# Graph convolutions on one core: waits taken from tables in POOL's and PE's loops, and the node scaling of the first one moved beside its last groups

## The edit

It makes two tables in the setup block, `freed` (for each half the steps after which its ring slots are free) and `fetch` (for each group the half that holds its last edge tile). POOL loads its count for `s_used` from `freed` and waits with it. SP waits for every half in turn and raises one semaphore (`s_c`) by one for each, and PE waits on that one for the half that `fetch` names, in every group. The block L714 is gone: in the first convolution DVE runs the three scaling operations behind the additions of groups 98 to 103, on 9, 8, 8, 8, 8 and 8 node tiles, and ACT stores them.

```diff
+                    v.memset(freed[:, 0:HALF_RING - 1], 0)...
+                    v.tensor_copy(freed[:, HALF_RING - 1:HALVES], krow[:, 0:(HALVES - HALF_RING + 1) * 8].rearrange(
+                        "p (h s) -> p h s", s=8)[:, :, 0])...
                     v.memset(big[:, NT * HID:(NT + GROUP - 1) * HID], 0.0)...
                     v.tensor_scalar(past[:], slot[:], 911.0, None, ALU.mult)...
+                    v.tensor_scalar(fetch[:], slot[:].rearrange("p (q s) -> p q s", s=GROUP)[:, :, GROUP - 1], 3, None,
+                                    ALU.arith_shift_right)...
...
                     @b.gpsimd
                     def _(g):
+                        freed_to = g.alloc_register(f"freed{conv}")
+                        freed_at = g.alloc_register(f"freed_at{conv}")
                         for p in range(HALVES):
                             if p >= HALF_RING:
-                                g.wait_ge(s_used.sem, s_used.base + min(8 * (p - HALF_RING) + 7 + NT, STEPS))
+                                g.load([freed_to], freed[0:1, p:p + 1])
+                                g.reg_alu(freed_at, freed_to, 0, ALU.max)
+                                g.wait_ge(s_used.sem, s_used.base + g.snap(freed_at, min_val=0, max_val=STEPS))
+                                g.nop(nofuse=True)
...
+                    @b.sync
+                    def _(sp):
+                        for p in range(HALVES):
+                            sp.wait_ge(s_row[p % HALF_RING].sem, s_row[p % HALF_RING].base + 128 * (p // HALF_RING + 1))
+                            sp.sem_inc(s_c.sem, 1)
+
+                    def ended_by(q):
+                        return 0 if q < HALVES else min(GROUP * q + GROUP - ETP + 1, NT)
                     if conv == 0:
                         @b.scalar
                         def _(a):
...
                             a.wait_ge(s_same.sem, s_same.base + 16 * HEADS)
+                            rows_of = t_gcn[1].rearrange("(n p) f -> p n f", p=P)
+                            for q in range(HALVES, 2 * TURNS):
+                                n = slice(ended_by(q - 1), ended_by(q))
+                                a.wait_ge(s_d.sem, s_d.base + q - HALVES + 1)
+                                a.dma_start(rows_of[:, n, :], acc[:, n, :]).then_inc(s_out.sem, 16)
+                            a.wait_ge(s_out.sem, s_out.base + 16 * (2 * TURNS - HALVES))
                     @b.tensor
                     def _(t):
                         for q in range(2 * TURNS):
...
+                            t.load([half_of], fetch[0:1, q:q + 1])
+                            t.reg_alu(half_at, half_of, 0, ALU.max)
+                            landed = t.snap(half_at, min_val=0, max_val=HALVES - 1)
...
                             t.wait_ge(s_hot.sem, s_hot.base + q + 1)
-                            if q < HALVES:
-                                t.wait_ge(s_row[q % HALF_RING].sem, s_row[q % HALF_RING].base + 128 * (q // HALF_RING + 1))
+                            t.wait_ge(s_c.sem, s_c.base + landed + 1)
...
                     @b.vector
                     def _(v):
                             v.tensor_tensor(nodes_at, nodes_at, sums(q), ALU.add).then_inc(s_added.sem, 1)
+                            if conv == 0 and q >= HALVES:
+                                n = slice(ended_by(q - 1), ended_by(q))
+                                wide = [P, n.stop - n.start, HID]
+                                dv = dinv[:, n].unsqueeze(2).to_broadcast(wide)
+                                v.wait_ge(s_added.sem, s_added.base + q + 1)
+                                v.tensor_tensor(acc[:, n, :], acc[:, n, :], dv, ALU.mult).then_inc(s_a.sem, 1)
+                                v.wait_ge(s_a.sem, s_a.base + q - HALVES + 1)
+                                v.tensor_tensor(acc[:, n, :], acc[:, n, :], b1[:].unsqueeze(1).to_broadcast(wide), ALU.add).then_inc(s_b.sem, 1)
+                                v.wait_ge(s_b.sem, s_b.base + q - HALVES + 1)
+                                v.scalar_tensor_tensor(acc[:, n, :], acc[:, n, :], 0.0, dv, ALU.max, ALU.mult).then_inc(s_d.sem, 1)
...
                 if conv == 0:
-                    with nc.Block() as b:
-                        @b.vector
-                        ... the three operations for each of seven chunks (L726, L729, L732)
-                        @b.sync
-                        ... a store for each chunk (L740) and the wait for all of them
```

More of the change, by code:

```diff
@@ L205, in gnn_ffn_kernel @@
         zero_row = sb("zero_row", [1, 512], BF16, gcn_rows)
+        fetch = sb("fetch", [1, PSTEPS // GROUP], I32, gcn_rows)
+        freed = sb("freed", [1, HALVES], I32, gcn_rows)
         w1 = sb("w1", [P, KD, HID], F32, gcn_rows)
@@ L337, in _ @@
                     v.memset(zero_row[:], 0.0).then_inc(c.sem, c.up())
+                    v.memset(freed[:, 0:HALF_RING - 1], 0).then_inc(c.sem, c.up())
+                    v.tensor_copy(freed[:, HALF_RING - 1:HALVES], krow[:, 0:(HALVES - HALF_RING + 1) * 8].rearrange(
+                        "p (h s) -> p h s", s=8)[:, :, 0]).then_inc(c.sem, c.up())
                     v.memset(big[:, NT * HID:(NT + GROUP - 1) * HID], 0.0).then_inc(c.sem, c.up())
@@ L340, in _ @@
                     v.tensor_scalar(past[:], slot[:], 911.0, None, ALU.mult).then_inc(c.sem, c.up())
+                    v.tensor_scalar(fetch[:], slot[:].rearrange("p (q s) -> p q s", s=GROUP)[:, :, GROUP - 1], 3, None,
+                                    ALU.arith_shift_right).then_inc(c.sem, c.up())
                     by_group = nrow[:].rearrange("p (q s) -> p q s", s=GROUP)
@@ L668, in _ @@
                         past_of = [t.alloc_register(f"past{conv}_{j}") for j in range(8)]
+                        half_of = t.alloc_register(f"half{conv}")
+                        half_at = t.alloc_register(f"half_at{conv}")
                         for q in range(2 * TURNS):
@@ L711, in gnn_ffn_kernel @@
                     s_row[h].after(128 * len(range(h, HALVES, HALF_RING)))
+                s_c.after(HALVES)
                 if conv == 0:
-                    with nc.Block() as b:
-                        @b.vector
[L716 to L732, removed]
-                        @b.sync
[L735 to L744, removed]
+                    for k in (s_a, s_b, s_d):
+                        k.after(2 * TURNS - HALVES)
+                    s_out.after(16 * (2 * TURNS - HALVES))
         gcn_rows.close()
```

## The program it belongs to

```python
edge_index = jnp.stack([src, dst])                      # 100000 edges, dst sorted, 6250 nodes
def gcn_conv(x, W, b, src, dst, num_nodes):
    h = x @ W
    ... s, d = src and dst with one loop per node added; deg = count of d
    dinv = jnp.where(deg > 0, jax.lax.rsqrt(deg), 0.0)
    msg = h[s] * (dinv[s] * dinv[d])[:, None]
    return jax.ops.segment_sum(msg, d, num_segments=num_nodes) + b
x = gcn_conv(layernorm(x), W1, b1, ...)   # 256 -> 128 columns
x = jax.nn.relu(x)
x = gcn_conv(x, W2, b2, ...)              # 128 -> 256 columns
dst = minimum((6250 * uniform(100000) ** 2).astype(int32), 99999), then sorted
```

## Where the time went without the edit

| | us |
|---|---|
| median of three runs | 4687.03 (4684.02 to 4688.88) |
| the profiled execution | 4687.02 |
| its span | 4685.2 |
| POOL busy | 2607.7 (56%) |
| PE busy | 2944.8 (63%) |
| DVE busy | 2124.8 (45%) |
| mean granted TensorE clock | 0.744 |

### Its profile

One profiled execution on the slowest core, in us unless ns is written; L12 is line 12 of the kernel. 1 busy time (PEld: TensorE's weight loads), 2 busy tenths in 40 slices (PEclk: granted clock), 3 DMA queues, 4 the chain that ended last, 5 costly groups with the idle time before them and its releaser, 6 DMA issues. The chain is left out here.

```text
span 4685.2 us, 48041 instructions
## 1 busy us (share of the span) xinstructions
PE 2944.8 (63%) x13048; PEld 2229.0 (48%) x13048; DVE 2124.8 (45%) x3783; ACT 769.9 (16%) x1807; POOL 2607.7 (56%) x2735
## 2 busy tenths in 40 slices
PE   2444444444344444444538989967888777867998
PEld 1333333333233333333437744446666666646665
DVE  7522222222422222222645344447777777864344
ACT  1200000000000000000324422223333333314222
POOL 3577777777477777776350042137777777742000
PEclk9766555556655555566659999978888888875999
DMA  3422222222222222221323355444444444430000
GB/s 93 91 53 53 53 53 53 53 53 53 56 53 53 53 53 53 53 53 45 103 92 118 108 173 197 170 156 139 139 139 138 135 139 138 140 120 21 16 16 24
DMA packets 200949, 409.95 MB, mean 87 GB/s; under 512 B 51843, under 2 KB 125203, under 8 KB 193780
## 3 DMA queue, kind: packets, MB, share of 16 engines
q0 software_dynamic: 102144, 246.72, 19.4%
q1 hardware_dynamic: 91252, 156.35, 9.6%
q10 hardware_dynamic: 7296, 3.70, 0.6%
HBM read 305.82 MB, written 104.44 MB: 88 GB/s over the span
## 5 line engine op out<-in xcount | busy, mean ns | idle before, releaser
L654 POOL DMA_INDIRECT ring<-t_gcn,idx x1568 | 1492.0, 952 | 564.8 <-issue 477.3
L682 PE MATMUL psum<-ring,big 128*128 x3328 | 754.5, 418 | 1095.9 <-DMA ring<-t_gcn,idx 1095.9
L682 PEld LDWEIGHTS psum<-ring,big 128*128 128x128 f32 x3328 | 702.2, 321 | 1242.4 <-issue 1242.4
L1521 POOL DMA_INDIRECT xs_ring<-t_msg,idx x832 | 798.9, 960 | 380.4 <-issue 253.1
L703 DVE TENSOR_TENSOR big<-big,psum 128x1024 f32 x208 | 254.0, 1221 | 1523.0 <-PE psum L682 1522.3
L1644 PE MATMUL psum<-xs_ring,a_hot 128*128 128x264 f32 x1456 | 406.8, 439 | 0.0
L1644 PEld LDWEIGHTS psum<-xs_ring,a_hot 128*128 128x128 f32 x1456 | 330.1, 227 | 74.7
L847 ACT ACTIVATE m_xa<-big,dinv 128x128 f32<-128x128 f32 x49 | 19.5, 401 | 2066.4 <-PEq L641 2066.4
L1409 PE MATMUL psum<-big,a_xnt 128*128 128x512 f32 x784 | 355.2, 596 | 0.5 <-ACT a_xnt L1381 0.5
L1314 POOL DMA_INDIRECT a_back<-t_y,m_addr x98 | 98.0, 1000 | 438.8 <-POOLq L1118 279.8
L430 DVE TENSOR_TENSOR big<-dloc,psum 128x1024 f32<-128x1024 f32 x208 | 252.3, 1214 | 11.3 <-PEq L609 7.2
(11 more groups left out here) (402 smaller groups left out, 4254.0 us busy)
## 6 DMA issues: line engine op xcount, KB each, us to landing
t_msg<-a_rows SPq DMA_DIRECT2D x49, 1056.0 KB, 3.9
a_near<-t_near SPq DMA_DIRECT2D x52, 512.0 KB, 4.3
ring<-t_gcn,idx POOLq DMA_INDIRECT x1568, 2.5
m_xin<-t_tok SPq DMA_DIRECT2D x105, 128.0 KB, 2.1
t_y<-m_yb SPq DMA_DIRECT2D x105, 128.0 KB, 2.0
xs_ring<-t_msg,idx POOLq DMA_INDIRECT x832
xs_ring<-in_x SPq DMA_DIRECT2D x7, 896.0 KB, 11.2
t_gcn<-big SPq DMA_DIRECT2D x14, 448.0 KB, 3.3
```

Of the source, the lines that this page charges most:

```text
L654: g.indirect_dma_start(out=ring[:, p % HALF_RING * 8 + j, :], out_offset=None, in_=t_gcn[conv], in_offset=bass.IndirectOffsetOnAxis(ap=idx ...
L682: m = t.matmul(sums(q)[:, to[j], :], hot[q % 2][:, j, :], ring[:, at[j], :], start=False, stop=j == 7, skip_group_check=True)
L1521: g.indirect_dma_start(out=ring[:, slot, :, :].rearrange("p h c -> p (h c)"), out_offset=None, in_=t_msg, in_offset=bass.IndirectOffsetOnA ...
```

## Forecast, written ahead of the run

POOL's issue of gathers was taken to bound both convolutions, so only what stands behind the last gather could go. 33.9 + 18.1 - 0.2 = 51.8 us less gave 4635.2 us, range 4629 to 4662.

## Measured

Faster: a run takes 1.1% less time than it did.

The changed kernel takes 4633.97 us (median of four runs, 4633.07 to 4634.88) against 4686.49 us of the kernel before on the same chip: ratio 0.9889, 95% interval 0.9878 to 0.9901, 52.5 us less. The forecast was 4635.2, 51.8 less. The profiled execution has a span of 4631.3 us, 53.9 less than before.

What follows compares the result with a forecast made beforehand.

Steps and rivals of the forecast that it cites:

- Six groups of seven go in front of the last half: End of each convolution: of seven groups formerly behind half 97, only group 103 stays behind it.
- Second convolution, 18.1 us: End of second convolution: next stage starts 18.1 us earlier, with POOL's drain ending the block (18.9 if it did not).
- First convolution, 33.9 us: End of first convolution: POOL gathers again sooner, a gain of 36.9 us minus d.
- d: Last groups of first convolution: POOL's delay from scaling operations holding gathers, 0.75 us a burst, 3.0 us; bounds 0 and 14.6.
- C: Tails of the convolutions: they shrink less than computed, through clock, DVE or store; 4640 to 4645 us, chance 0.06.
- D: Group waits: no effect, groups still wait for their own half because of wrong tables; chance 0.01.
- POOL's new instructions at nothing: POOL's queue, 178 halves: about 0.41 us each, costed at nothing because read about 14 us ahead; 73 us if uncovered.
- The setup, 0.2 us: Setup block: the third of DVE's new operations stands on its chain and costs 0.2 us.

Runs made afterwards that it cites:

- the tables alone: Changed kernel with the tables for PE and POOL kept, but scaling and stores back in their own block as in the kernel before: 4649.26 us, ratio 0.9924.
- the shortened group 103: Changed kernel with seven of the eight matmuls of group 103 in the second convolution left out: 4632.25 us, a single run.
- the added bursts of 1024 columns: Changed kernel with three more dependent two-SBUF-input DVE operations behind the additions of groups 10 to 89 of the second convolution: 4661.81 us, a single run.
- the kernel with 782: Changed kernel with b2, dinv and b1 read from PSUM, group 101's store held, and two padding gathers per convolution left out: 4616.85 us, ratio 0.9853.

## Afterwards

### Why the prediction was right

- **The bound is POOL's issue, and only what stands behind the last gather can go.** The stretch from first to last gather is 977.4 us before and 977.5 after in the second convolution. In the first it is 990.0 and 990.9: 1.45 us of new holds, less the 0.7 us by which the one old hold was shorter.
- **Six groups of seven go in front of the last half.** Shown by the timeline after; the tables alone are worth 35.8 us.
- **Second convolution, 18.1 us.** From 28.58 to 10.40 us behind the last gather's start: 18.18. That POOL's drain takes over from DVE, by about 1 us, is shown by the shortened group 103.
- **First convolution, 33.9 us.** The gap went from 54.7 to 18.6 us, 36.2 less, and the last gather came 1.0 us later against the span's start: 35.15 in all. From PE's start to the next gather the sum said 3.90 + 1.22 + 3.78 + 4.65 = 13.55; measured 13.19, where the store and barrier took 4.28 and the rest 8.91.
- **d, the hold of the gathers: mis-sized.** The mechanism was right: three operations with two SBUF inputs a burst, the gather held from 0.12 us after its start to the operation's end. The size was 3.0 us; the four bursts cost 0.69, 0.22, 0.31 and 0.23 us, 1.45 in all. Here is that of group 98, the longest, in the changed kernel:

```profile
1140.00 1.36 DVE L740 TENSOR_TENSOR big<-big,dinv 128x1152 f32<-128x1152 f32 x1
1140.85 1.33 POOL L666 DMA_INDIRECT ring<-t_gcn,idx  x1 [0.30 <-issue]
...
1142.48 1.09 POOL L666 DMA_INDIRECT ring<-t_gcn,idx  x1 [0.30 <-issue]
```

  I had taken a random phase, a half of 1.22 us for the first gather. The phase is not random: the burst follows a landing, and the landing follows a gather, at distances that change little. In the four bursts here 0.20 to 0.39 us of the first operation are left when the gather is held; in the added bursts of 1024 columns it is 0.03 to 0.43 in 69 of 80, but 1.0 in the other 11. That none of those was among the four is luck, as far as the runs tell: one would have cost 0.8 us more. The later operations cost by the difference of two pitches, 1.26 or 1.40 us of DVE's against 1.25 of POOL's.
- **A cost that I left out:** the stores of ACT run beside the last gathers, and group 103 starts 5.4 us behind the last gather's start and not 4.3: 1.1 us, of which the store explains 0.8 on average over eight profiles and the rest is not explained. It took back most of the 1.55 us that d was too large by. The hold of the 13.2 us operation was also 0.7 us shorter than before (12.88 us for that gather against 13.56; 12.8 to 14.0 in the kernels that have it), which is only phase, and store and barrier took 0.4 us less. 33.9 + 1.55 - 1.1 + 0.7 + 0.4 = 35.4 against 35.15. So the sum is closer than its terms, and that is luck. In the trace the next stage starts 53.2 us earlier than before (2233.16 and 2179.98), not 51.8.
- **Rivals C and D.** Of C only that late start came true. DVE was not late: it ended the scaling of group 102 at 1180.90, before PE ended group 103 at 1182.60. D is out by the timeline.
- **POOL's new instructions at nothing.** Right, and with a margin: eight times as many change nothing. POOL's load takes 288 ns, near DVE's 305 from which I took it. The 600 ns that the Trainium skill gives as the least time of a register load ("DMA: Bandwidth & Descriptors", "Latency and other measured facts") are twice what the trace has.
- **The setup, 0.2 us.** L405 started at 71.89 before, and its counterpart starts at 72.14: 0.25.

On the second input in SBUF the Trainium skill, "SBUF — State Buffer", section "Who interferes with whom", has a rule and an inference. The trace agrees with the rule that two SBUF inputs on DVE shut out a GpSimd instruction that reads SBUF. It disagrees with the inference that tensor_tensor does not stall a DMA of POOL, at least for gathers that read their indices from SBUF: 13 us came back when that input went to PSUM. Whether the read of the indices or the making of the descriptors was held, no run shows.

### What to carry to other kernels

Where one engine's issue binds a loop, look at what stands behind that engine's last instruction, and let the consumers wait for what they need and not for their own number; of two edits at such a tail one can be worth almost nothing without the other, so price them together. A queue that is read far ahead hides register loads even on the engine that binds; the record of the drain at the loop's end, which starts long before the last instruction, tells how far. Before placing DVE work beside gathers of POOL, count its inputs in SBUF: moving one broadcast vector to PSUM gave 13 us here.

### What I had not expected of the hardware

- Dependent DVE operations with two SBUF inputs let one gather through at each boundary. The cost hangs on the phase of the first and on two pitches: three operations of 1.22 us cost POOL 0.30 us on average, three of 1.36 us 0.57, and a burst that starts just before a gather 1.0 us or more.
- POOL's drain ends 9.21 to 9.22 us after its last gather's end, at both convolutions' ends in all twelve profiles with 784 gathers a convolution (9.05 in the kernel with 782), and the block can't end before it.
- A store of 512 KB issued beside the gathers makes the one that started 0.1 to 0.2 us before it land 3.6 to 4.0 us after its start and not 2.5, and the next one after 2.9 to 3.5 (groups 99 and 100 in the kernels that store there).
